# Weight clipping moved from GpSimd to ScalarE and VectorE, with new instruction orders

## The edit

Rounding stays on ScalarE. For GATE and VAL a Relu on ScalarE then adds 1 minus the large constant and cuts below zero, giving bfloat16; for OUT VectorE does the same with a float32 `tensor_scalar`. A bfloat16 `tensor_scalar` on VectorE (minimum with 2, minus 1) finishes each matrix. GpSimd's `clip_weights` and ScalarE's `ternary` are gone. Of the four early additions on VectorE, `fold(0, 0)`, `fold(1, 0)` and `fold(1, 1)` go to GpSimd, and `fold(0, 1)` stays. The lists of all engines and the DMA queue are written in a new order.

```diff
         @block.gpsimd
...
+            pool.memset(lift[:, :], 1.0 - ROUND)
...
-            def clip_weights(n):
-                pool.wait_ge(rounded[n], 1)
-                pool.tensor_scalar(w_raw[:, n, :], w_raw[:, n, :], ROUND - 1, ROUND + 1,
-                                   ALU.max, ALU.min).then_inc(clipped[n], 1)
...
             rstd1_of(0)
             rstd1_of(1)
+            rstd1_of(2)
+            pairs(1, 1)
             skip_pairs(0)
-            pairs(1, 1)
+            scale_bias(VAL)
+            fold(0, 0)
             skip_pairs(1)
-            rstd1_of(2)
             pairs(2, 1)
-            scale_bias(VAL)
             pairs(2, 0)
             rstd1_of(3)
-            clip_weights(VAL)
             rstd2_of(0)
-            clip_weights(GATE)
+            skip_pairs(2)
+            fold(1, 0)
+            fold(1, 1)
+            rstd1_of(4)
+            pairs(3, 0)
...
         @block.scalar
...
-            def ternary(n):
-                act.wait_ge(clipped[n], 1)
-                act.activation(w_t[:, n, :], w_raw[:, n, :], ACT.Copy, bias=-ROUND)\
-                   .then_inc(w_ready[n], 1)
+            def lift_weights(n):
+
+                act.wait_ge(rounded[n], 1)
+                if n == 0:
+                    act.wait_ge(setup_ready, 1)
+                act.activation(w_t[:, n, :], w_raw[:, n, :], ACT.Relu, bias=lift[:, :])\
+                   .then_inc(lifted[n], 1)
...
         @block.vector
...
+            def lift_weights(n):
+
+                dve.wait_ge(rounded[n], 1)
+                dve.tensor_scalar(w_t[:, n, :], w_raw[:, n, :], 1.0 - ROUND, 0.0,
+                                  ALU.add, ALU.max).then_inc(lifted[n], 1)
+
+            def clip_weights(n):
+                dve.wait_ge(lifted[n], 1)
+                dve.tensor_scalar(w_t[:, n, :], w_t[:, n, :], 2.0, 1.0, ALU.min,
+                                  ALU.subtract).then_inc(w_ready[n], 1)
...
-            fold(0, 0)
-            product(1, 0)
+            residual(0)
             product(1, 1)
-            fold(0, 1)
-            fold(1, 0)
-            residual(0)
-            product(2, 0)
+            clip_weights(GATE)
             max_x(0)
```

More of the change, by code:

```diff
@@ L57, in build @@
         minus_half = sb("minus_half", [P, 1])
+        lift = sb("lift", [P, 1])
         ob = sb("ob", [P, L])
@@ L403, in add_out_bias, with round_weights @@
                                    ALU.add).then_inc(xb_ready, 1)
-            def clip_weights(n):
-                pool.wait_ge(rounded[n], 1)
-                pool.tensor_scalar(w_raw[:, n, :], w_raw[:, n, :], ROUND - 1, ROUND + 1,
-                                   ALU.max, ALU.min).then_inc(clipped[n], 1)
+            def round_weights(n):
+                pool.wait_ge(inv_gam_ready, n + 1)
+                pool.tensor_scalar(w_raw[:, n, :], w_raw[:, n, :], inv_gam[:, n:n + 1], ROUND,
+                                   ALU.mult, ALU.add).then_inc(rounded[n], 1)
             def scale_bias(n):
@@ L436, in _ @@
+            pairs(3, 0)
+            rstd2_of(1)
+            fold(2, 0)
+            fold(2, 1)
+            rstd1_of(5)
             pairs(3, 1)
             add_out_bias(0)
-            skip_pairs(2)
-            pairs(3, 0)
-            add_out_bias(1)
[L441 to L446, removed]
+            pairs(4, 1)
+            skip_pairs(3)
+            rstd2_of(2)
+            rstd1_of(6)
@@ L447, in _ @@
+            pairs(4, 0)
+            add_out_bias(1)
             fold(3, 0)
-            clip_weights(OUT)
-            rstd1_of(6)
             fold(3, 1)
[L451 to L454, removed]
+            pairs(5, 1)
             add_out_bias(2)
             skip_pairs(4)
+            rstd1_of(7)
+            pairs(5, 0)
             rstd2_of(3)
-            pairs(5, 0)
-            pairs(5, 1)
             fold(4, 0)
+            fold(4, 1)
@@ L461, in _ @@
+            pairs(6, 1)
+            skip_pairs(5)
             rstd1_of(8)
[L462 to L476, removed]
@@ L477, in _ @@
-            rstd1_of(14)
[L478 to L485, removed]
+            pairs(6, 0)
+            rstd2_of(4)
+            fold(5, 0)
+            fold(5, 1)
+            pairs(7, 1)
+            skip_pairs(6)
+            add_out_bias(3)
+            for t in range(9, 14):
+                rstd1_of(t)
+                pairs(t - 2, 0)
+                rstd2_of(t - 4)
+                fold(t - 3, 0)
+                fold(t - 3, 1)
+                pairs(t - 1, 1)
+                add_out_bias(t - 5)
+                skip_pairs(t - 2)
@@ L486, in _ @@
+            pairs(12, 0)
+            rstd2_of(10)
+            fold(11, 0)
+            pairs(13, 0)
+            fold(11, 1)
+            rstd1_of(14)
+            add_out_bias(9)
             skip_pairs(12)
-            add_out_bias(9)
-            fold(12, 0)
-            pairs(13, 0)
             pairs(13, 1)
             rstd2_of(11)
+            fold(12, 0)
             fold(12, 1)
+            pairs(14, 0)
+            skip_pairs(13)
             add_out_bias(10)
-            pairs(14, 0)
@@ L498, in _ @@
             add_out_bias(11)
-            skip_pairs(13)
-            fold(13, 0)
+            rstd1_of(15)
+            fold(13, 1)
             add_out_bias(12)
-            fold(13, 1)
+            pairs(15, 1)
             skip_pairs(14)
             pairs(15, 0)
-            pairs(15, 1)
+            rstd2_of(13)
             fold(14, 0)
-            rstd2_of(13)
             fold(14, 1)
@@ L689, in _ @@
             mean_of(2)
+            centre1(2)
+            square1(2)
+            mean_of(3)
             evacuate_vT(1)
-            centre1(2)
-            mean_of(3)
-            square1(2)
+            normalise1(2)
             abs_sum(VAL)
-            normalise1(2)
+            round_weights(GATE)
             centre1(3)
+            lift_weights(GATE)
             evacuate_vT(2)
-            round_weights(GATE)
+            round_weights(VAL)
             square1(3)
-            scale_bias(GATE)
-            round_weights(VAL)
             abs_sum(OUT)
@@ L704, in _ @@
             square2(0)
+            mean_of(4)
+            lift_weights(VAL)
             normalise1(3)
-            ternary(VAL)
+            centre1(4)
+            square1(4)
+            quantise_x(0)
+            scale_bias(GATE)
             evacuate_vT(3)
-            quantise_x(0)
+            seed_gate(0, 0)
+            evacuate_xqT(0)
             dequant_scales(0)
[L710 to L714, removed]
@@ L715, in _ @@
-            centre1(4)
+            mean_of(5)
             centre2(1)
-            square1(4)
+            square2(1)
             silu(0, 0)
-            square2(1)
+            normalise1(4)
             seed_gate(0, 1)
-            normalise1(4)
-            mean_of(5)
             centre1(5)
             square1(5)
+            quantise_x(1)
+            mean_of(6)
+            evacuate_vT(4)
+            dequant_scales(1)
+            normalise1(5)
+            centre1(6)
             silu(0, 1)
-            normalise1(5)
@@ L740, in _ @@
+            quantise_x(2)
+            normalise1(6)
+            dequant_scales(2)
             centre1(7)
             square1(7)
-            seed_gate(1, 1)
             quantise_hidden(0)
+            seed_gate(2, 0)
+            evacuate_xqT(2)
+            mean_of(8)
+            row_integers(0)
+            silu(2, 0)
             centre2(3)
-            silu(1, 1)
-            evacuate_vT(5)
-            seed_gate(2, 0)
+            seed_gate(2, 1)
             square2(3)
-            quantise_x(2)
@@ L750, in _ @@
-            evacuate_xqT(2)
-            dequant_scales(2)
+            evacuate_vT(6)
             normalise1(7)
-            mean_of(8)
             centre1(8)
+            silu(2, 1)
             square1(8)
-            silu(2, 0)
-            seed_gate(2, 1)
             quantise_x(3)
[L759 to L762, removed]
+            quantise_hidden(1)
+            seed_gate(3, 0)
+            evacuate_xqT(3)
+            row_integers(1)
@@ L763, in _ @@
+            mean_of(9)
+            dequant_scales(3)
+            silu(3, 0)
+            seed_gate(3, 1)
+            evacuate_vT(7)
+            centre2(4)
+            square2(4)
             normalise1(8)
-            mean_of(9)
-            evacuate_xqT(3)
             centre1(9)
-            seed_gate(3, 0)
             square1(9)
[L769 to L774, removed]
@@ L775, in _ @@
-            silu(3, 0)
+            silu(3, 1)
+            quantise_x(4)
+            seed_gate(4, 0)
+            evacuate_xqT(4)
+            dequant_scales(4)
+            quantise_hidden(2)
+            silu(4, 0)
+            row_integers(2)
+            mean_of(10)
+            evacuate_vT(8)
+            centre2(5)
+            square2(5)
+            seed_gate(4, 1)
             normalise1(9)
-            mean_of(10)
-            seed_gate(3, 1)
             centre1(10)
-            quantise_x(4)
```

(398 more changed lines are left out.)

333 lines of the change are left out of this document (87 added, 246 removed).

## The program it belongs to

```python
def bit_linear(x, w, b):
    gamma_x = jnp.clip(jnp.max(jnp.abs(x), axis=-1, keepdims=True), 1e-05, None)
    scale_x = 127.0 / gamma_x
    x_dq = jnp.clip(jnp.round(x * scale_x), -128.0, 127.0) / scale_x
    gamma_w = jnp.clip(jnp.mean(jnp.abs(w)), 1e-05, None)
    w_dq = jnp.clip(jnp.round(w / gamma_w), -1.0, 1.0) * gamma_w
    return jnp.einsum('bsd,hd->bsh', x_dq, w_dq) + b

# v = layernorm(x), x1 = x2 = context; all cut into (B, H, 8, L)
kv = vr[:, :, :, None, :] * x2r[:, :, None, :, :]
y = irfft(rfft(kv, n=2 * L) * rfft(k, n=2 * L)[None, :, None, None, :])[..., :L]
y = y + kv * skip
x = x + jnp.einsum('bhijl,bhil->bhjl', y, x1r).reshape(B, D, L)

h = layernorm(x)
gate = silu(bit_linear(h, gate_w, gate_b))
val = bit_linear(h, val_w, val_b)
return x + bit_linear(gate * val, out_w, out_b)
```

## Baseline

| what | value |
|---|---|
| median of 3 runs | 202.98 us (202.52 to 203.44) |
| the profiled execution | 202.34 us, span 200.6 us |
| TensorE (PE) busy | 170.6 us, 85% of the span |
| VectorE (DVE) busy | 161.0 us, 80% |
| ScalarE (ACT) busy | 150.6 us, 75% |
| GpSimd (POOL) busy | 162.3 us, 81% |
| mean granted TensorE clock | 0.937 |

### Profiler output for the unedited kernel

The page is one execution under the profiler, slowest core; times in us unless marked ns, Lnnn a source line. Parts: engine busy times, 40 slices in busy tenths (PEclk is TensorE's granted clock), DMA queues, the critical chain, the costliest instruction groups (busy, mean ns, idle before and its releaser), DMA issues. The chain is left out here.

```text
span 200.6 us, 3273 instructions
## 1 busy us (share of the span) xinstructions
PE 170.6 (85%) x759; PEld 95.9 (48%) x759; DVE 161.0 (80%) x373; ACT 150.6 (75%) x316; POOL 162.3 (81%) x134
## 2 busy tenths in 40 slices
PE   7686972694964999999999999999999999997652
PEld 7443430352523334655546464656556465664241
DVE  0479981963692379998999989999999999989972
ACT  4555971558585498989879989997988887788950
POOL 0263999999999979999999999999999998361230
PEclk9998896578797599999999999999999999999998
DMA  6799500004000006140710443313031130510002
GB/s 153 268 418 402 197 29 0 2 2 131 0 28 0 0 0 156 32 106 25 185 52 3 136 73 82 78 31 78 28 78 36 44 82 16 107 36 29 26 0 82
DMA packets 20611, 16.20 MB, mean 81 GB/s; under 512 B 13552, under 2 KB 18032, under 8 KB 20080
## 3 DMA queue, kind: packets, MB, share of 16 engines
q1 hardware_dynamic: 20592, 16.00, 27.9%
HBM read 10.75 MB, written 2.10 MB: 64 GB/s over the span
## 5 line engine op out<-in xcount | busy, mean ns | idle before, releaser
L225 POOL TENSOR_TENSOR kv<-vT,ct_all 128x1024 f32<-128x1024 f32 x29 | 62.1, 2157 | 4.5 <-ACT vT L582 4.4
L253 POOL TENSOR_TENSOR sum<-prod 128x512 f32<-128x512 f32 x27 | 34.5, 1276 | 0.0
L646 ACT ACTIVATE silu_g<-g_bank,scales 128x512 f32<-128x512 f32 x30 | 20.5, 683 | 11.5 <-PE v_bank L1536 11.3
L1055 DVE TENSOR_TENSOR hid<-v_bank,silu_g 128x512 f32<-128x512 f32 x30 | 20.7, 689 | 10.4 <-ACT silu_g L646 9.8
L1468 PE MATMUL y_a<-kv,toep 128*128 128x512 f32 x44 | 23.2, 608 | 2.8 <-issue 2.5
L1468 PE MATMUL y_b<-kv,toep 128*128 128x512 f32 x42 | 25.2, 685 | 0.4 <-issue 0.4
L1049 DVE TENSOR_SCALAR v_bank<-bias_rep,inv_x 128x512 f32<-128x512 f32 x30 | 22.5, 750 | 0.2
L1468 PE MATMUL y_c<-kv,toep 128*128 128x512 f32 x42 | 21.7, 597 | 0.0
L407 POOL TENSOR_SCALAR w_raw<-w_raw 128x2048 f32<-128x2048 f32 x3 | 21.2, 7077 | 0.3
L633 ACT ACTIVATE g_bank<-bias_rep,inv_x 128x512 f32<-128x512 f32 x30 | 20.6, 688 | 0.3
L1063 DVE TENSOR_REDUCE hmax<-hid 128x1 f32<-128x1024 f32 x16 | 19.4, 1210 | 0.1
(11 more groups left out here) (123 smaller groups left out, 383.2 us busy)
## 6 DMA issues: line engine op xcount, KB each, us to landing
x_all<-in_x SPq DMA_DIRECT2D x8, 256.0 KB, 3.2
ct_all<-in_ct SPq DMA_DIRECT2D x8, 256.0 KB, 3.8
toep<-in_toep SPq DMA_DIRECT2D x16, 128.0 KB, 2.1
out<-res SPq DMA_DIRECT2D x16, 128.0 KB, 1.8
w_raw<-in_gw SPq DMA_DIRECT2D x1, 1024.0 KB, 8.5
w_raw<-in_vw SPq DMA_DIRECT2D x1, 1024.0 KB, 10.7
bias_rep<-in_bias SPq DMA_DIRECT2D x1, 1024.0 KB, 11.2
w_raw<-in_ow SPq DMA_DIRECT2D x1, 1024.0 KB, 13.0
```

The lines of the kernel that those rows point to most:

```text
L225: eng.tensor_tensor(o.rearrange("p (i b j) -> p i b j", i=NH, j=NH), vT[:, t % 2, half * P:(half + 1) * P].rearrange("p (b i) -> p i b", i=NH)
L253: eng.tensor_tensor(sum4[:, t % 2, columns_of(half)], src[:, 0:UNIT], src[:, UNIT:], ALU.add).then_inc(sum4_done[half], 1)
L646: act.activation(silu_g[:, columns_of(half)], gate_bank(t, half)[:, :], ACT.Silu, scale=scales[:, t % 2, 0:1]).then_inc(silu_done[half], 1)
L1055: dve.tensor_tensor(hid[:, t % 2, columns_of(half)], val_bank(t, half)[:, :], silu_g[:, columns_of(half)], ALU.mult)\
```

## Forecast, written ahead of the run

GpSimd was taken to bound the early part, TensorE the later; 17.4 us less on GpSimd, of which three quarters, 13 us, arrive: 203 - 13 = 190 us, range 183 to 199.5 us.

## On the chip

| | before | after |
|---|---|---|
| median | 202.75 us (201.58 to 203.44, 4 runs) | 187.29 us (186.55 to 187.68, 4 runs) |
| span of the profiled execution | 200.6 us | 185.3 us |
| mean granted TensorE clock | 0.937 | 0.972 |

What follows compares the result with a forecast made beforehand.

Steps and rivals of the forecast that it cites:

- GpSimd's queue bounded the first tiles: First 80 us: GpSimd full, TensorE not; three weight clips of 7.08 us each stand there, pairs and additions queue behind.
- GpSimd has 17.4 us less to do: On GpSimd: 21.2 us of clips leave, three additions of 1.28 us arrive, 17.4 us less.
- VectorE comes out about even: On VectorE: three additions, 7.3 us, leave; one float32 lift and three bfloat16 minima arrive, at most 8 us in all.
- Three quarters of the 17.4 us arrive, 13 us: At the kernel's end: 13 us of GpSimd's 17.4 us arrive, as the early stretch then nearly fills the other engines.
- Warm matmuls help: TensorE's early matmuls: at a low clock each costs up to twice as much, so a warmer clock helps; no separate size.
- The later part stays bound by TensorE: Later part: TensorE stays the bound, with the same matmuls for each tile, so not all 17.4 us reaches the end.
- The new orders could put 2 us into each later tile, for 206 us: About ten tiles with TensorE full: some 2 us wait each, 20 us, ending near 206 us; chance of slower 0.13.

## Looking back

### Why the prediction was right, and where a step of it was not

The prediction was 190 us, in a range from 183 to 199.5 us; 187.29 us were measured, against 202.75 us before.

The main cause is as forecast: GpSimd's queue bounded the first tiles, and three weight clips of 7.08 us each stood in it. In the kernel before, what the first clip held up was a short instruction of tile 0's second layer norm (`rstd`). ScalarE had finished its input at 29.1 us, and it ran at 34.41 us, as GpSimd's timeline shows:

```profile
27.25 7.08 POOL L407 TENSOR_SCALAR w_raw<-w_raw 128x2048 f32<-128x2048 f32 x1
34.41 0.57 POOL L380 TENSOR_TENSOR rstd<-var,minus_half 128x1 f32<-128x1 f32 x1
```

VectorE waited 4.40 us for that instruction, and TensorE 5.73 us for the quantised row that comes of it:

```profile
35.08 0.21 DVE L1019 TENSOR_SCALAR range_x<-xmax,rstd 128x1 f32<-128x1 f32 x1 [4.40 <-POOL rstd L380]
```

```profile
36.99 0.40 PE L1517 MATMUL z_bank<-ident,xq 128*128 128x128 bf16 x2 [5.73 <-ACT xq L607]
```

Moving the clip alone, with orders and early additions left as they were, took the kernel to 188.73 us, 13.7 us less than the kernel before. The new orders with the clips back on GpSimd took 205.79 us. Three GpSimd passes of the clip's form that no engine waits for, added to the kernel after, cost 17.9 us (205.17 us). So it is the time in GpSimd's queue that cost, and no wait for clipped weights is needed for it.

- *GpSimd has 17.4 us less to do* (21.2 us of clips less three additions of 1.28 us). The page has 15.6 us less. Other GpSimd instructions became longer: the 29 pair products rose from 62.1 to 64.3 us, and the one bias scaling from 1.45 to 2.15 us. (Rows of one engine overlap a little, so they do not add up to the page's figure.)
- *VectorE comes out about even* (three additions of 2.42 us off, at most 8 us of weight passes on). The four passes took 5.4 us and the additions fell from 9.6 to 1.2 us, so VectorE has 3.0 us less. The bound from wider or slower rows was on the safe side. With the three additions put back on VectorE the kernel took 190.35 us, some 3 us more by a narrow margin, so their leaving helped as well.
- *Three quarters of the 17.4 us arrive, 13 us.* No row stood behind the three quarters, so that it came close is in part luck. The addition that ends tile 4's attention stage (`residual`) moved from 82.28 to 68.48 us, 13.8 us, and tile 15's by 13.3 us. The reason given, that the other engines are then nearly full, fits: from 30 to 40 and from 60 to 70 us each of them is busy for 8.1 us or more of 10. What held back the rest was not tested. What the sum did not have is the end: from tile 15's `residual` to the last instruction it is 18.05 us instead of 20.0 us. The span fell by 15.3 us in all. With the clip alone moved the end still takes 19.9 us, and in five profiles of kernels with the new orders it takes 17.4 to 18.3 us, so the 2 us belong to the new orders; the times of the two kernels, 188.73 and 187.29 us, have intervals that overlap.
- *Warm matmuls help.* From 30 to 40 us the granted clock was 0.60 before, and 0.66 from 60 to 70 us. Both lie between the two levels of 1.2 and 2.4 GHz, and in both stretches TensorE had stood still, for 5.73 and 2.50 us. Of two rows of one form in its timeline the one soon after the second wait takes twice the time of the one that ran when the clock was back (1.00 from 70 to 80 us):

```profile
65.96 2.04 PE L1468 MATMUL y_b<-kv,toep 128*128 128x512 f32 x2 [0.40 <-issue]
...
71.27 1.02 PE L1468 MATMUL y_a<-kv,toep 128*128 128x512 f32 x2
```

With the clip moved the clock is 1.00 in both windows, under old orders and new. How much of the 15.5 us this is was not separated.
- *The later part stays bound by TensorE.* This is only half of it. The part stayed as it was (98.3 us from tile 4 to tile 15 before, 98.8 us after), and TensorE is full there. But leaving out four matmuls of 512 columns in each of seven tiles moved neither the time (187.24 us) nor the 9.2 us between tiles, and neither did taking 11 us off GpSimd there (189.19 us). With TensorE lighter GpSimd was still busy for 60.00 of 60 us, and with GpSimd lighter TensorE was, both without a wait. So two engines with some 9.2 us of work a tile hold the pace side by side; the prediction had seen that GpSimd never rests there, but named TensorE alone as the bound.
- *The new orders could put 2 us into each later tile, for 206 us.* They did not: the eleven tiles from 4 to 15 take 0.5 us more in all.

### What to carry to other kernels

A one-time job that takes 7 us on a full engine is priced by what queues behind it on that engine, not by who reads its result: three such passes on a tile that nobody reads cost 17.9 us here, and the real clips at the same places 18.5 us. Read the early stretch for itself, where one engine is full and the others idle at a low clock; what is gained there stays to the end (13.8 us at tile 4, 13.3 us at tile 15), if the steady part behind it keeps its pace. And where two engines of a steady stretch are full, making one of them lighter settles nothing about it, as the other can hold the same pace: look for every engine that never waits, and test those together.

### What the runs showed of the hardware

In these runs a VectorE pass on the weights and a GpSimd instruction that overlapped did not both keep their usual length; in the longer cases the one that began second paid. In the kernel after, the three bfloat16 minima over 128x2048 took 0.68, 1.20 and 2.21 us. The slowest in VectorE's timeline, and what GpSimd did around it (start, length in us):

```profile
29.46 2.21 DVE L968 TENSOR_SCALAR w_t<-w_t 128x2048 bf16<-128x2048 bf16 x1
```

```profile
26.86 4.26 POOL L226 TENSOR_TENSOR kv<-vT,ct_all 128x1024 f32<-128x1024 f32 x2
31.08 1.00 POOL L375 TENSOR_TENSOR rstd<-var,minus_half 128x1 f32<-128x1 f32 x1
```

The minimum began while GpSimd's pair products ran, ended 0.55 us after them (31.67 against 31.12), and GpSimd's next small instruction took 1.00 us where 0.55 us is usual. The one of 1.20 us also began within a GpSimd instruction and ended 0.55 us after it. The one of 0.68 us began 0.17 us into a GpSimd instruction of one column; there GpSimd's took 0.89 us. The float32 lift, which began 0.17 us before a pair product, took 1.29 us; there the pair product paid, with 3.14 us where 2.15 us is usual:

```profile
54.50 1.29 DVE L963 TENSOR_SCALAR w_t<-w_raw 128x2048 bf16<-128x2048 f32 x1
```

```profile
54.67 3.14 POOL L226 TENSOR_TENSOR kv<-vT,ct_all 128x1024 f32<-128x1024 f32 x1
```

With the three GpSimd passes that nobody reads added, the lift began within such a pass and took 6.00 us, in that run's timelines of VectorE and GpSimd:

```profile
64.97 6.00 DVE L969 TENSOR_SCALAR w_t<-w_raw 128x2048 bf16<-128x2048 f32 x1
```

```profile
62.81 7.08 POOL L412 TENSOR_SCALAR spare<-spare 128x2048 f32<-128x2048 f32 x1
69.97 3.35 POOL L256 TENSOR_TENSOR sum<-prod 128x512 f32<-128x512 f32 x2
```

The lift ended 1.08 us after the pass (70.97 against 69.89), and the two additions behind took 3.35 us where 2.5 us is usual. The Trainium skill, page "SBUF — State Buffer", section "Who interferes with whom", says that VectorE in its faster two-port modes and GpSimd hold a shared pair of ports for a whole instruction each, and that the later one is fully blocked. The longer cases above agree with it. The same section of the Trainium skill has a VectorE instruction with two inputs in SBUF contend with a GpSimd instruction that reads SBUF. That fits one addition of the kernel before, which took 4.12 us in the middle of a clip, where 0.68 us was its fastest. It ended 2.0 us before the clip did, so it was not held to the clip's end:

```profile
35.99 4.12 DVE L253 TENSOR_TENSOR sum<-prod 128x512 f32<-128x512 f32 x1
```

```profile
35.07 7.08 POOL L407 TENSOR_SCALAR w_raw<-w_raw 128x2048 f32<-128x2048 f32 x1
```
